# Row statistics of the expert stage: fourteen batches inside the last attention pair, two between the first rows

**Trace summary.** One profiled execution on the slowest core, in us unless ns is written; L12 is line 12 of the kernel. 1 busy time (PEld: TensorE's weight loads), 2 busy tenths in 40 slices (PEclk: granted clock), 3 DMA queues, 4 the chain that ended last, 5 costly groups with the idle time before them and its releaser, 6 DMA issues.

```text
span 770.1 us, 19083 instructions
## 1 busy us (share of the span) xinstructions
PE 681.0 (88%) x5965; PEld 461.4 (60%) x5966; DVE 497.8 (65%) x1052; ACT 439.1 (57%) x837; POOL 350.9 (46%) x402
## 2 busy tenths in 40 slices
PE   3579999999999499989999999999998899648886
PEld 2447767766766355554666666655656799535553
DVE  6868878888886787542233332333777888867775
ACT  3468877887878454424555555554343433148884
POOL 3055655665666106720334444314660475325552
PEclk9879999999999679998999999999999999859998
DMA  6633434344330004431355554536652360000011
GB/s 192 212 100 96 136 106 118 113 115 125 105 102 30 22 11 137 158 79 35 115 170 155 172 164 151 175 119 212 203 194 89 109 227 1 0 1 8 29 34 42
DMA packets 76115, 83.98 MB, mean 109 GB/s; under 512 B 28578, under 2 KB 61218, under 8 KB 76068
## 3 DMA queue, kind: packets, MB, share of 16 engines
q1 hardware_dynamic: 72996, 74.98, 31.8%
q0 software_dynamic: 3072, 8.39, 3.2%
HBM read 43.90 MB, written 29.10 MB: 95 GB/s over the span
## 4 chain that ended last, share of the span: by engine, by line
PE 57%; DVE 21%; issue 9%; ACT 7%; POOL 2%; DMA 2%; DVEq 1%; ACTq 1%; POOLq 0%; PEldq 0%; PEld 0%; SPq 0%
PE ps L1648 5%; PE ps L1650 5%; PE ps L1649 5%; PE ps L1698 5%; PE ps L1767 5%; PE ps L1700 4%; PE ps L1699 4%; DVE smax L1165 3%; PE ps L1768 2%; PE ps L1710 2%; PE ps L1575 2%; PE ps L1590 2%; PE ps L1577 2%; PE ps L1591 2%; PE ps L1555 2%
## 5 line engine op out<-in xcount | busy, mean ns | idle before, releaser
L732 POOL TENSOR_TENSOR plo<-probs,phi 128x512 f16<-128x512 f32 x96 | 115.9, 1217 | 87.0 <-ACT probs L898 86.3
L1297 DVE SCALAR_TENSOR_TENSOR act<-ps,sil 128x512 f32<-128x512 f32 x71 | 48.9, 689 | 121.2 <-ACT sil L934 121.1
L895 ACT ACTIVATE phi<-ps 128x512 f16<-128x512 f32 x128 | 77.4, 605 | 37.0 <-PE ps L1591 33.7
L934 ACT ACTIVATE sil<-ps 128x512 f32<-128x512 f32 x71 | 42.3, 595 | 95.1 <-PE ps L1700 57.5
L774 POOL TENSOR_TENSOR kvs<-wstage 128x512 f32<-128x512 f32 x32 | 42.1, 1317 | 114.4 <-DMA wstage<-in_keys 79.5
L1165 DVE TENSOR_REDUCE smax<-ps 128x4 f32<-128x512 f32 x128 | 85.7, 681 | 9.1 <-PE ps L1577 8.9
L940 ACT ACTIVATE ahi<-act 128x512 f16<-128x512 f32 x71 | 44.7, 630 | 60.9 <-DVE act L1297 60.9
L898 ACT ACTIVATE probs<-ps 128x512 f32<-128x512 f32 x128 | 77.1, 603 | 2.0 <-POOL plo L732 1.9
L1301 DVE TENSOR_TENSOR alo<-act,ahi 128x512 f16<-128x512 f32 x71 | 49.4, 696 | 43.0 <-ACT ahi L940 43.0
L1698 PE MATMUL ps<-whi,xsT 128*128 x156 | 60.4, 387 | 4.1 <-issue 4.0
L1575 PE MATMUL ps<-mqk,c 128*128 128x512 f16 x128 | 50.6, 395 | 15.2 <-issue 8.1
(11 more groups left out here) (252 smaller groups left out, 2015.7 us busy)
## 6 DMA issues: line engine op xcount, KB each, us to landing
wstage<-in_experts SPq DMA_DIRECT2D x32, 384.0 KB, 3.3
kv_rows<-kvs SPq DMA_DIRECT2D x32, 384.0 KB, 2.5
kv<-kv_rows SPq DMA_DIRECT2D x16, 768.0 KB, 4.4
y_rows<-ys SPq DMA_DIRECT2D x39, 128.0 KB, 1.7
x_rows<-zeros SPq DMA_DIRECT2D x7, 640.0 KB, 4.8
wstage<-in_experts SPq DMA_DIRECT2D x16, 192.0 KB, 2.4
ctxT<-in_ctxT SPq DMA_DIRECT2D x8, 256.0 KB, 3.0
qst<-qhi SPq DMA_DIRECT2D x16, 128.0 KB
```

The costliest lines, as they stand in the source:

```text
L732: pool.tensor_tensor(plo[:, tr % 4, :], probs[:, tr % 2, :], phi[:, tr % 4, :], ALU.subtract).then_inc(plo_ready[0], 1)
L895: a.activation(phi[:, tr % 4, :], ps[:, 2 + tr % 2, :], ACT.Exp, scale=SCALE)
```

**Old kernel.**

- time, median of 3 runs: 773.29 us (772.17 to 775.46)
- the profiled execution: its own time, its span: 771.99 us, 770.1 us
- PE busy: 681.0 us (88%)
- DVE busy: 497.8 us (65%)
- ACT busy: 439.1 us (57%)
- share of the chain that ended last: PE 57%, DVE 21%, issue 9%, ACT 7%

**Computes.**

```python
x = x + jnp.tanh(g_xattn[0]) * _L0_xattn_ref(_layernorm(x, axis=-1), ...)
x = x + jnp.tanh(g_ffn[0]) * _L0_ffn_ref(_layernorm(x, axis=-1), router_w, ...)
...
def _layernorm(x, axis=-1, eps=1e-05):
    m = jnp.mean(x, axis=axis, keepdims=True)
    v = jnp.var(x, axis=axis, keepdims=True)
    return (x - m) / jnp.sqrt(v + eps)
```

**Change tried.**

`rsqrt` is rewritten with `root_step`, which issues one of its twelve instructions by number. Means and roots of batches 0 to 13 are made in pass 8 of attention: the means at the end of step 7, three root steps at the end of each of steps 8 to 11. The block after `attention_done` goes. Batches 14 and 15 get their means after `rows(0)` to `rows(2)`, and two root steps in each of the first six turns of the loop over rows. In that loop `low_rows(b + 2)` now stands ahead of `rows(b + 3)`.

```diff
+            def root_step(sl, k):
+                if k == 0:
+                    return v.tensor_scalar(var[:, sl], mv[:, sl, 1], EPS_LN, None, ALU.add)
...
+                if k % 3 == 0:
+                    return v.scalar_tensor_tensor(ntmp[:, sl], rstd[:, sl], -0.5, rstd[:, sl], ALU.mult, ALU.mult)
+                if k % 3 == 1:
+                    return v.tensor_tensor(ntmp[:, sl], ntmp[:, sl], var[:, sl], ALU.mult)
+                return v.scalar_tensor_tensor(rstd[:, sl], ntmp[:, sl], 1.5, rstd[:, sl], ALU.add, ALU.mult)
+
+            ROOT_STEPS = 12
...
+                    if jr == PAIRS and s == 7:
+                        row_means(0, B - 2)
+                    if jr == PAIRS and s in (8, 9, 10, 11):
+                        for k in range(3 * (s - 8), 3 * (s - 7)):
+                            ch.link(root_step(slice(0, B - 2), k))
...
             meet(v, attention_done)
-            for b in range(B):
-                ch.step(v.bn_aggr(mv[:, b, :], stats[:, b, :]))
-            ch.wait()
-            rsqrt(0, B)
             v.wait_ge(router_ready, 1)
             v.scalar_tensor_tensor(rtlo[:], rt32[:], WS, rthi[:], ALU.mult, ALU.subtract).then_inc(router_ready, 1)
...
+            last_two = slice(B - 2, B)
             for b in range(3):
                 rows(b)
+            row_means(B - 2, 2)
             for b in range(2):
                 low_rows(b)
             for b in range(B):
+                if b < ROOT_STEPS // 2:
+                    for k in (2 * b, 2 * b + 1):
+                        ch.wait()
+                        ch.step(root_step(last_two, k))
+                        if k % 2 == 0 and b + 2 < B:
+                            low_rows(b + 2)
+                elif b + 2 < B:
+                    low_rows(b + 2)
+                if b == ROOT_STEPS // 2:
+                    ch.wait()
                 if b + 3 < B:
                     if b >= 1:
                         v.wait_ge(rows_kept, b)
                     rows(b + 3)
-                if b + 2 < B:
-                    low_rows(b + 2)
                 if by_vector(b):
```

More of the change, by code:

```diff
@@ L1052, in _ @@
             ch = Chain(v, dve_chain)
-            def rsqrt(n0, n):
[L1056 to L1063, removed]
+            def root_step(sl, k):
+                if k == 0:
+                    return v.tensor_scalar(var[:, sl], mv[:, sl, 1], EPS_LN, None, ALU.add)
+                if k == 1:
+                    return v.tensor_scalar(ntmp[:, sl].bitcast(I32), var[:, sl].bitcast(I32), 1, None, ALU.logical_shift_right)
+                if k == 2:
+                    return v.tensor_scalar(rstd[:, sl].bitcast(I32), ntmp[:, sl].bitcast(I32), -1.0, float(0x5F3759DF), ALU.mult, ALU.add)
+                if k % 3 == 0:
[4 more added lines that the diff above has]
+            ROOT_STEPS = 12
+            def rsqrt(n0, n):
+                for k in range(ROOT_STEPS):
+                    ch.link(root_step(slice(n0, n0 + n), k))
             def normal(dst, b):
```

**Effect.** Slower: a run takes 0.82% more time than it did.

| | before | after |
|---|---|---|
| time, median | 771.1 us (768.21 to 775.71, 13 runs) | 778.0 us (774.07 to 779.18, 13 runs) |
| ratio to before, 95% interval | | 1.0082 (1.0067 to 1.0098) |
| profiled execution: time, span | 771.99 us, 770.1 us | 774.07 us, 772.2 us |

The change costs 0.82% of 771.1 us, about 6.3 us (5.2 to 7.6). The 773.29 us shown ahead of the prediction are the median of the first three of these runs of before.

What follows compares the result with a forecast made beforehand. DVE was taken to set the time between attention and the shared experts. Terms: -1.6 + 0.7 + 0.5 + 5.4 = +5.0 us, less perhaps 0.3, giving 778.0 us from 773.29 us, range 774.5 to 780.5.

Steps and rivals of the forecast that it cites:

- the order in the loop over rows: Loop over rows: low_rows(b + 2) ahead of rows(b + 3) makes turns serial, 1.25 us against 0.83, 5.0 us more over twelve.
- The gain that was kept small: Behind attention: 3.80 us of statistics go, but DVE waits for the router's high half, so first rows gain only 1.6 us.
- the delay of attention's end: Last attention pass: fourteen aggregations ahead of the attT copy, and root steps, end attention and the router's load 0.7 us later.
- the last two batches' means and first steps: Before the fourth rows: means and first root steps of the last two batches add 0.5 us.
- A shorter end behind the last rows: At the end, PE has no backlog, which takes perhaps 0.3 us off the loss.
- The root steps inside the loop: Loop over rows: root steps add some 0.4 us on top of the 5.0 us of serial turns.

**Why the prediction was right, and which step of it missed.**

The forecast was 778.0 us, 4.7 us more than the 773.29 us it was reckoned from, with the order of two instructions in the loop over rows as the largest term. The kernel took 778.0 us against 771.1 us, a ratio of 1.0082 (1.0067 to 1.0098), so about 6.3 us more. The direction and the largest term were right; another term was too small by 2.2 us.

**The main cause: the order in the loop over rows.** The prediction said that with the low half of batch b + 2 ahead of the rows of batch b + 3, a turn becomes serial and takes 1.25 us instead of 0.83. In the trace it takes 1.24 us, 0.48 us of it DVE's wait for ACT's high half. Twelve turns went from 9.99 to 15.23 us, 5.24 us more, where 5.4 was forecast (root steps included). With this order alone put into the kernel before, the time rose to a ratio of 1.0073 (1.0048 to 1.0098), and with the old order put back into the changed kernel it was 0.9996 (0.9976 to 1.0015). DVE starts its instructions in the order in which they stand: the rows of batch b + 3 wait for nothing but stand behind an instruction that waits for ACT, and ACT's next work is to be made from just those rows. The Trainium skill, "PSUM — Partial Sum Buffer", section "Engine vs sequencer instructions", says of VectorE, ScalarE and GpSimd that their queues are "strict FIFO"; the trace agrees, since the rows start right behind the low half in each turn (272.07, then 272.41), though their own inputs had long been there.

**The gain that was kept small.** DVE's 3.80 us of statistics left the stretch behind attention, but the forecast gave only 1.6 us for it, because the router's weights are loaded and split after attention. The first rows followed the last statistics of attention after 2.25 us instead of 3.94 us, 1.7 us less, and DVE idled 2.16 us for ACT's router half.

**The step that missed: the delay of attention's end.** The prediction put it at 0.7 us, from the aggregations ahead of the copy of batch 14's turned attention result (attT) and the root steps ahead of what follows. It was 2.9 us. The aggregations did delay that copy by 1.06 us as supposed. What was left out is that root steps would not keep their 0.17 us beside GpSimd: the two integer steps took 1.07 and 1.08 us, and DVE's sum for batch 14 was 2.26 us late. With the root steps moved behind GpSimd's last subtraction they took 0.18 and 0.17 us, and that sum was 0.54 us late, which is what the aggregations alone cost it; the other 1.7 us are the two integer steps'. The rest of the 2.9 us, about 0.6, lies in the last batch, where PE's granted clock was 0.50 (1.2 GHz throughout) over 5 us against 0.77 before. These 0.6 us can't be put down to the statistics: with the statistics of this pass left out altogether the clock was 0.61 there and the last sum 0.55 us late, and with the order alone changed, attention as before, they were 0.70 and 0.4 us. With the statistics of this pass left out the ratio was 1.0042 (1.0019 to 1.0064), so they account for about 3 us of the changed kernel's time.

**The smaller terms.** Between the first and the fourth rows 0.75 us were added, where 0.5 was forecast for the last two batches' means and first steps. They are not all the means': with the order alone changed 0.34 us were added there, since a third low half now stands ahead of the fourth rows, and with the old order put back 0.27 us. A shorter end behind the last rows was given as a possible 0.3 us; it was 2.92 us against 2.94 before, nothing. The root steps inside the loop, forecast at some 0.4 us, cost 0.3 us with the old order (12 turns in 10.33 us against 9.99) and 0.2 us with the new (15.23 against 15.02).

Together this is +2.9 - 1.7 + 0.75 + 5.24 = +7.2 us at the logits, where the prediction had +5.0 less 0.3. That the forecast time was met exactly is partly chance: it was reckoned from a median of three runs, 773.29 us, which thirteen runs put at 771.1 us, so a start 2.2 us too high made good a rise forecast 2.2 us too small (4.7 against 6.9 us between the medians), of which the delay of attention's end is the main part.

**What isn't settled.** Putting the old order back regained 0.86% of the time, about 6.6 us, while the logits came only 5.4 us earlier; the two intervals together leave the regain uncertain by about 2 us, so this difference may be none. The logits were then still 1.8 us later than before, and the time equal (by its interval at most 1.2 us longer). In the profiled executions the granted clock in the 23 us from the start of the routed experts on lies between 0.85 and 1.00; between the kernel before (0.85) and the changed one (1.00) this moved later work by about 2.5 us. Whether it covers the 1.8 us was not tried.

**What to carry to other kernels.**

In a loop where two in-order engines hand a tile back and forth, issue the producer for a later tile ahead of the instruction that waits for the other engine; swapping two lines cost more here than all the statistics that the change hid. Before statistics are moved off the path, look at what else the next stage waits for: here the router's load kept 2.2 of 3.8 us. Filling an engine's idle time in a drain phase was not free here: check whether the filler ends before the input that the engine would otherwise wait for, and whether an engine that is still at work holds it up, as GpSimd held up the integer steps.

**What the runs showed of the hardware that was not expected.**

Integer steps of 14 columns waited until GpSimd's running instruction had ended. GpSimd's three subtractions in the changed kernel, from the timelines of three narrow windows (the second row holds the second and the third, the third row the third alone):

```profile
247.75 1.16 POOL L732 TENSOR_TENSOR plo<-probs,phi 128x512 f16<-128x512 f32 x1 [0.83 <-ACT probs L898]
```

```profile
248.87 2.26 POOL L732 TENSOR_TENSOR plo<-probs,phi 128x512 f16<-128x512 f32 x2
```

```profile
249.98 1.15 POOL L732 TENSOR_TENSOR plo<-probs,phi 128x512 f16<-128x512 f32 x1
```

The second takes 1.15 us, so it ends at about 250.02, and the third at 251.13; the integer steps end at 250.05 and 251.17. Each was issued while a subtraction ran and ended 0.03 to 0.04 us behind it, and so they did in the kernel with the old order put back (the steps end at 250.23 and 251.34, the subtractions at 250.19 and 251.31). Without GpSimd at work they take 0.17 to 0.18 us, both in the kernel before and with the steps moved. The Trainium skill, "SBUF — State Buffer", section "SBUF: two separate sides", says that VectorE and GpSimd share a pair of ports as an exclusive lock, held for the whole instruction, which VectorE needs in its two-port modes or, against an instruction of GpSimd that reads SBUF, with two SBUF inputs. The trace agrees for these two one-source steps, which ended 0.03 to 0.04 us behind GpSimd; no run here shows in which mode they ran.
